# Turned probabilities copied inside the last masked maximum, and inverse sums repeated by GpSimd and turned, in an eight-core decoder layer

**Profiler page.** How to read it: one execution, slowest core, us unless ns; L and a number is a source line. 1 busy time by engine, 2 the same in 40 slices (tenths; PEclk the granted TensorE clock), 3 DMA queues, 4 the chain that set the end, 5 groups by cost and what they waited for, 6 DMA issues and landing times.

```text
span 159.2 us, 2882 instructions; the slowest of 8 cores (158.3 to 159.2 us)
## 1 busy us (share of the span) xinstructions
PE 152.8 (96%) x1099; PEld 133.9 (84%) x1099; DVE 119.0 (75%) x193; ACT 91.1 (57%) x222; POOL 4.5 (3%) x14
## 2 busy tenths in 40 slices
PE   7995999999999999999999999999999999999993
PEld 7852588898677798999898898898898999998992
DVE  1345145798798997976696996996997959998972
ACT  3104118968995903439387297297294864699110
POOL 2300000000000011000000000000000000000010
PEclk9999999999999999999999999999999999999999
DMA  5899999999999999999999989999998920000001
GB/s 169 89 342 314 373 287 325 337 348 344 340 299 317 354 342 298 285 304 365 328 317 358 342 278 375 324 334 323 354 333 278 263 80 6 0 0 0 0 4 66
DMA packets 10957, 40.60 MB, mean 255 GB/s; under 512 B 1344, under 2 KB 4672, under 8 KB 6976
## 3 DMA queue, kind: packets, MB, share of 16 engines
q1 hardware_dynamic: 10944, 40.42, 78.1%
HBM read 40.15 MB, written 0.26 MB: 254 GB/s over the span
## 4 chain that ended last, share of the span: by engine, by line
PE 84%; DMA 6%; DVE 4%; SPq 3%; issue 1%; DVEq 0%
PE psum L821 30%; PE psum L799 10%; PE psum L800 10%; PE psum L801 10%; DMA raw<-in_value 6%; PE psum L784 6%; PE psum L976 4%; PE psum L1014 4%; PE psum L809 2%; PE psum L869 2%; SPq L275 1%; PE psum L887 1%; DVE probsT L548 1%; DVE probs L540 1%; SPq L294 1%
## 5 line engine op out<-in xcount | busy, mean ns | idle before, releaser
L519 DVE TENSOR_TENSOR split_lo<-raw,split_hi 128x1024 fp32r<-128x1024 f32 x36 | 42.6, 1217 | 5.2 <-ACT split_hi L346 5.2
L346 ACT ACTIVATE split_hi<-raw 128x1024 fp32r<-128x1024 f32 x36 | 36.3, 1049 | 0.0
L821 PE MATMUL psum<-xT,raw 128*128 128x128 f32 x256 | 29.9, 275 | 0.0
L821 PEld LDWEIGHTS psum<-xT,raw 128*128 128x128 f32 x256 | 29.5, 192 | 0.3
L821 PE MATMUL psum<-ctx,raw 128*128 128x128 f32 x192 | 23.2, 276 | 0.0
L821 PEld LDWEIGHTS psum<-ctx,raw 128*128 128x128 f32 x192 | 22.3, 192 | 0.4 <-issue 0.3
L397 ACT ACTIVATE xprobs<-xprobs,xnmax 128x128 f32<-128x128 f32 x32 | 12.5, 391 | 17.1 <-DVE xnmax L568 17.1
L355 ACT ACTIVATE probs<-probs,nmax 128x128 f32<-128x128 f32 x32 | 12.4, 390 | 5.9 <-DVE nmax L542 5.8
L799 PE MATMUL psum<-split_hi,cT_hi 128*128 128x512 f32 x36 | 15.4, 428 | 0.0
L800 PE MATMUL psum<-split_lo,cT_hi 128*128 128x512 f32 x36 | 14.2, 395 | 0.0
L801 PE MATMUL psum<-split_hi,cT_lo 128*128 128x512 f32 x36 | 14.1, 393 | 0.0
(11 more groups left out here) (134 smaller groups left out, 242.2 us busy)
## 6 DMA issues: line engine op xcount, KB each, us to landing
raw<-in_query SPq DMA_DIRECT2D x8, 1024.0 KB, 11.9
raw<-in_out SPq DMA_DIRECT2D x8, 1024.0 KB, 10.5
raw<-in_key SPq DMA_DIRECT2D x7, 1024.0 KB, 14.0
raw<-in_value SPq DMA_DIRECT2D x7, 1024.0 KB, 13.7
pos<-in_pos SPq DMA_DIRECT2D x8, 256.0 KB, 12.2
raw<-in_own_q SPq DMA_DIRECT2D x4, 256.0 KB, 7.7
raw<-in_value SPq DMA_DIRECT2D x2, 512.0 KB, 10.4
raw<-in_key SPq DMA_DIRECT2D x2, 512.0 KB, 11.9
```

The lines of the kernel that those rows point to most:

```text
L346: nc.scalar.activation(half_of(split_hi, PLACE[m] % SPLIT, half), half_of(raw, slot(m), half), ACT.Copy).then_inc(s_hi, 1)
L519: nc.vector.tensor_tensor(half_of(split_lo, PLACE[m] % SPLIT, half), half_of(raw, slot(m), half), half_of(split_hi, PLACE[m] % SPLIT, half ...
L821: ins = nc.tensor.matmul(dst[:, h * P:(h + 1) * P], weights, rows[:, c, :], start=c == 0, stop=c == DC - 1)
```

**Starting point.**

| | us |
|---|---|
| three timed runs | 162.14, 182.93, 181.92 (median 181.92) |
| the profiled execution's own time | 160.97 |
| its span, first to last instruction, slowest core | 159.2 (cores 158.3 to 159.2) |
| TensorE busy in the span | 152.8 (96%) |
| VectorE busy | 119.0 (75%) |
| ScalarE busy | 91.1 (57%) |
| GpSimd busy | 4.5 (3%) |

**Computes.**

```python
x = x + own_attention(layernorm(x), w_qkv, w_o)          # 32 heads of 16, 8 key/value heads, rotary, causal
x = x + cross_attention(layernorm(x), ctx, mask, bias, ln_weight, w_q, w_k, w_v, w_out)   # 32 heads of 128
x = x + layernorm(x) @ (sum_k alphas[k] * bases[k]).T

# own attention, after the rotary step
scores = einsum('bhsd,bhtd->bhst', xq, keys) * scale
scores = where(causal, scores, -inf)
probs = softmax(scores, axis=-1)
out = einsum('bhst,bhtd->bhsd', probs, values)
out = out.transpose(0, 2, 1, 3).reshape(bs, seq, 512) @ w_o
```

**Patch.** The last head's masked maximum is cut into its add and its reduction, and the copy of the turned probabilities of head 5 is put between them. The reciprocal of the sums moves behind the first low half of `("value", 2)`. The turn of the sums, its copy to SBUF, and the product that spread the inverses are gone: GpSimd writes each inverse 16 times along the row into `norm`, and TensorE turns those 512 columns in four turns at step 11. The first high and low halves of `("own_out", 0)` also change place: the second high half now comes ahead of the copy of the attention rows on ScalarE, and the first low half ahead of their product with the inverses on VectorE.

```diff
@@ -328,9 +325,9 @@
                 nc.gpsimd.affine_select(causal[:], causal[:], [[-1, P]], ALU.is_ge, MASKED, base=0, channel_multiplier=1).then_inc(s_causal, 1)
                 pool.wait_ge(s_fill, 1)
                 power(rstd[:, 0:1], var_eps[:, 0:1], s_ln[0], 3, s_rstd[0])
-                pool.wait_ge(s_ident, 2)
                 pool.wait_ge(s_rturn, 1)
-                nc.gpsimd.tensor_copy(spread.rearrange("h (n i) -> h n i", i=HD), identF[0:SH, 0:SH].unsqueeze(2).to_broadcast([SH, SH, HD])).then_inc(s_heads, 1)
+                pool.wait_ge(s_rsum, 1)
+                nc.gpsimd.tensor_copy(norm[:].rearrange("p (h i) -> p h i", i=HD), rsum[:].unsqueeze(2).to_broadcast([P, SH, HD])).then_inc(s_repeated, 1)
                 power(rstd[:, 1:2], var_eps[:, 1:2], s_ln[1], 4, s_rstd[1])
                 power(rms[:], mean_square[:], s_ln[1], 7, s_rms)
                 power(rstd[:, 2:3], var_eps[:, 2:3], s_ln[2], 6, s_rstd[2])
@@ -450,10 +447,10 @@
                 values_out(2)
                 act.wait_ge(s_spread, 1)
                 nc.scalar.activation(attn[:], inversePS, ACT.Copy).then_inc(s_inverse, 1)
+                hi(("own_out", 0), 1)
                 for half, chunks in enumerate(HALF_CHUNKS):
                     act.wait_ge(s_attn, half + 1)
                     nc.scalar.activation(ownT_hi[:, chunks.start:chunks.stop].rearrange(flat), xT[:, chunks.start:chunks.stop].rearrange(flat), ACT.Copy).then_inc(s_ahi, 1)
-                hi(("own_out", 0), 1)
                 hi(("value", 4), 0)
                 hi(("value", 4), 1)
                 values_out(3)
@@ -531,15 +528,20 @@
 
                     nc.vector.scalar_tensor_tensor(dst, rows, rstd[:, 0:1], table.unsqueeze(1).to_broadcast([P, heads, table.shape[1]]), ALU.mult, ALU.mult).then_inc(done, 1)
 
-                def own_max(j):
-
+                def own_add(j):
                     dve.wait_ge(s_score, j // 2 + 1)
                     if j >= PROBS:
                         dve.wait_ge(s_pturn, j - PROBS + 1)
                     made = ownScorePS[j % 2].rearrange("p b (r k) -> p b r k", r=2)
                     nc.vector.tensor_tensor(probs[:, j % PROBS].rearrange("p (b r) k -> p b r k", b=2), made, causalF.unsqueeze(1).unsqueeze(1).to_broadcast([P, 2, 2, P]), ALU.add).then_inc(s_masked, 1)
+
+                def own_reduce(j):
                     dve.wait_ge(s_masked, j + 1)
                     nc.vector.tensor_reduce(nmax[:, j, :], probs[:, j % PROBS], axis=X, op=ALU.max, negate=True).then_inc(s_nmax, 1)
+
+                def own_max(j):
+                    own_add(j)
+                    own_reduce(j)
 
                 def own_probsT_out(j):
                     dve.wait_ge(s_pturn, j + 1)
@@ -669,24 +670,23 @@
                 own_max(6)
                 own_probsT_out(4)
                 lo(("value", 1), 1)
-                own_max(7)
+                own_add(7)
                 own_probsT_out(5)
+                own_reduce(7)
                 own_probsT_out(6)
+                lo(("value", 2), 0)
                 dve.wait_ge(s_exp, SKV)
-                nc.vector.reciprocal(rsum[:, 0:SH], osums[:].rearrange(flat)).then_inc(s_rsum, 1)
-                lo(("value", 2), 0)
+                nc.vector.reciprocal(rsum[:], osums[:].rearrange(flat)).then_inc(s_rsum, 1)
                 lo(("value", 2), 1)
                 own_probsT_out(7)
-                dve.wait_ge(s_sumturn, 1)
-                nc.vector.tensor_copy(rsumT[0:SH, :], sumsTurnPS[0:SH, 0:P]).then_inc(s_sumT, 1)
                 lo(("value", 3), 0)
                 lo(("value", 3), 1)
+                lo(("own_out", 0), 0)
                 own_attn_out()
                 for half, chunks in enumerate(HALF_CHUNKS):
                     dve.wait_ge(s_ahi, half + 1)
                     nc.vector.tensor_tensor(ownT_lo[:, chunks.start:chunks.stop].rearrange(flat), xT[:, chunks.start:chunks.stop].rearrange(flat),
                                             ownT_hi[:, chunks.start:chunks.stop].rearrange(flat).bitcast(F32), ALU.subtract).then_inc(s_alo, 1)
-                lo(("own_out", 0), 0)
                 lo(("own_out", 0), 1)
                 lo(("value", 4), 0)
                 lo(("value", 4), 1)
@@ -887,17 +887,9 @@
                             ins = nc.tensor.matmul(weighedPS[t * WIN:(t + 1) * WIN, c * P:(c + 1) * P], values, probsT[:, j % DC, r * P:(r + 1) * P], start=h == 0, stop=h == 1)
                     ins.then_inc(s_pv, 1)
 
-                def own_turn_sums():
-                    pe.wait_ge(s_rsum, 1)
-                    nc.tensor.transpose(sumsTurnPS[:, 0:P], rsum[:], identF).then_inc(s_sumturn, 1)
-
-                def own_spread_inverses():
-
-                    pe.wait_ge(s_sumT, 1)
-                    pe.wait_ge(s_heads, 1)
-                    for c in range(DC):
-                        ins = nc.tensor.matmul(inversePS[:, c * P:(c + 1) * P], spread[:, c * P:(c + 1) * P], rsumT[0:SH, :], start=True, stop=True)
-                    ins.then_inc(s_spread, 1)
+                def own_turn_inverses():
+                    pe.wait_ge(s_repeated, 1)
+                    turn(inversePS, norm).then_inc(s_spread, 1)
 
                 def own_output():
                     m = NUMBER[("own_out", 0)]
@@ -911,13 +903,11 @@
                     if s % 2 == 0 and s < SKV:
                         own_scores(s // 2)
                     if s == 11:
-                        own_spread_inverses()
+                        own_turn_inverses()
                     if s >= 5 and s % 2 == 1:
                         own_weigh((s - 5) // 2)
                     if 0 <= s - 2 < SKV:
                         own_turn_probs(s - 2)
-                    if s == 10:
-                        own_turn_sums()
 
                 def project_out(i, chunks):
 
```

More of the change, by code:

```diff
@@ L134, in decoder_layer @@
         nmax, osums = (sb(n, [P, SKV, REP], F32) for n in ("nmax", "osums"))
-        rsum, rsumT = (sb(n, [P, P], F32) for n in ("rsum", "rsumT"))
+        rsum = sb("rsum", [P, SH], F32)
         mask = sb("mask", [P, P], U8)
@@ L140, in decoder_layer @@
         lastT_hi, lastT_lo = head_hi[:, 0], head_lo[:, 0]
-        spread = norm[0:SH, :]
         alphas = sb("alphas", [P, NK, DC], F32)
@@ L180, in decoder_layer @@
         weighedPS = bank[7]
-        sumsTurnPS = bank[2]
         inversePS = bank[3]
@@ L214, in decoder_layer @@
             sem(n) for n in ("own_scores", "own_masked", "own_max", "own_exp", "own_probs_turned", "own_probsT_out", "own_weighed", "own_attn_out"))
-        s_heads, s_rsum, s_sumturn, s_sumT, s_spread, s_inverse = (
-            sem(n) for n in ("own_heads_spread", "own_sums_inverted", "own_sums_turned", "own_sumsT_out", "own_inverses_spread", "own_inverses_out"))
+        s_rsum, s_repeated, s_spread, s_inverse = (sem(n) for n in ("own_sums_inverted", "own_inverses_repeated", "own_inverses_turned", "own_inverses_out"))
         s_kTout, s_valout, s_qTout = (sem(n) for n in ("kT_out", "values_out", "qT_out"))
@@ L624, in _ @@
                 nc.vector.memset(vpad[:], 0.0).then_inc(s_pad, 1)
-                nc.vector.memset(rsum[:], 1.0).then_inc(s_pad, 1)
                 dve.wait_ge(s_x, 16)
@@ L641, in _ @@
                 nc.vector.tensor_tensor(krep[:], rot1k, rot2k, ALU.add).then_inc(s_krot, 1)
-                dve.wait_ge(s_pad, 2)
+                dve.wait_ge(s_pad, 1)
                 nc.vector.tensor_scalar(vpad[:, :, HD:2 * HD], own_v, rstd[:, 0:1], None, ALU.mult).then_inc(s_kvcopy, 1)
```

**Estimate beforehand.** The prediction took TensorE to bound this stretch: 0.75, 0.34 and perhaps 0.2 to 0.4 us put it 1.3 to 1.5 us ahead, of which about 1.1 stays. From about 161.6 us that gives 160.5 us, range 159.2 to 162.2.

**Outcome.** The edit saved 0.65% of the run time.

Ten executions of each kernel were timed on the same chip:

| | kernel before | changed kernel |
|---|---|---|
| lowest three, us | 161.99, 162.03, 162.14 | 160.92, 161.02, 161.50 |
| median of all ten, us | 182.08 | 181.40 |
| ratio, with its 95% interval | | 0.9935 [0.9905, 0.9964] |

A forecast was written before the change was run, and what follows sets the result against it.

The forecast's parts named there:

- about 1.1 us would reach the rest of the kernel: Residual add 1.1 us earlier; the normalisation behind it feeds the second turn of rows, so about 1.1 us passes on.
- nothing later takes it back: After this stretch nothing waits on a load, so TensorE's saving should stay up to the next chain of small steps.
- TensorE sets the end of the stretch: In the changed stretch the chain of waits runs through TensorE's products almost without a break.
- The three terms on TensorE: Three savings on TensorE's path in this stretch, together putting it 1.3 to 1.5 us ahead.
- 0.75 us of shorter products: Inverses on TensorE: four turns at 0.44 us replace the 1.08 us product and 0.11 us turn of sums.
- 0.34 us of idle: Seventh turn of probabilities: TensorE's wait for a copy behind the maximum's reduction goes, 0.34 us.
- 0.2 to 0.4 us for own_out's earlier low half: Output projection: first low half made ahead of the attention rows, so their projection starts perhaps 0.2 to 0.4 us sooner.
- GpSimd's copy, with about 2.5 us to spare, cost nothing: GpSimd's copy of the inverses: old one took 0.60 us, about 2.5 us before TensorE needs it; no cost charged.
- strongest way to the other side: GpSimd copy takes 2.4 us, holds up VectorE's low halves, TensorE waits about 2.2 us; about 163.0 us, no separate chance.
- put the residual add 1.1 us earlier: VectorE's add after four low halves: VectorE loses a 0.28 us copy and waits around it; 1.1 us earlier, not 1.5.
- let the later exponentials pass: Reordered last reduction delays the exponentials by about 0.6 us, but the last turn of probabilities has room for that.
- executions like the shorter one of the three times before: Whole kernel: earlier times were two near 182 us and one 162.14; only the latter kind was forecast, from about 161.6.

**Why the prediction was right on the gain and wrong on the time and on one cost.**

**The main cause.** The measured gain, about 1.05 us of 162, is what TensorE and VectorE both shed on the way to the output projection own_out, less a new collision with GpSimd. The larger part comes from the inverses: the four turns hold 0.44 us of TensorE's chain where the turn of the sums and the product held 1.19, and VectorE no longer waits for either. With this alone in the kernel before, own_out's first product, the residual add and the first query product each came 0.68 us sooner; with only the copy moved ahead of the reduction, 0.54 to 0.55 us. In the full change, counted on core 0 from the last own-score products, TensorE reached own_out 1.25 us sooner (15.61 against 16.86) and VectorE the residual add behind it 1.08 us sooner (18.96 against 20.04). Of the two VectorE now comes last: the turn of the rows normalised behind that add holds 0.64 us instead of 0.44, and the first query product comes 1.09 us sooner. All behind it takes the same 95.6 us.

In the kernel before, VectorE's chain up to the residual add held these two waits, here in its timeline on the slowest core:

```profile
47.75 0.28 DVE L681 COPY rsumT<-psum 32x128 f32<-32x128 f32 x1 [0.31 <-PE psum L892]
...
50.94 0.76 DVE L555 TENSOR_TENSOR xT<-psum,attn 128x256 f32<-128x256 f32 x2 [0.64 <-ACT attn L452]
```

It stood 0.31 us for the turned sums, worked 0.28 us on their copy, and stood 0.64 us for the spread inverses, which TensorE made and ScalarE copied: 1.23 us. With the copy of turned probabilities moved ahead it also passed that place 0.52 us sooner. Against these 1.75 us stand two new losses, a wait of 0.17 us for a high half and 0.44 us of collision with GpSimd. That leaves 1.14 us, and 1.08 was measured. The end of the stretch moved by the same amount as the residual add, within 0.02 us, in four of the six other kernels. In the two others, with the old way of the inverses put back and with the copy put back behind the maximum, TensorE came last, and the end fell back by 0.11 to 0.12 us against the add.

**The forecast that about 1.1 us would reach the rest of the kernel** was right: 1.09 us on the first query product. So was the claim that nothing later takes it back. That TensorE sets the end of the stretch holds less well: in the changed kernel its turn of rows waited about 0.2 us for VectorE.

**The three terms on TensorE** (0.75 us of shorter products, 0.34 us of idle, 0.2 to 0.4 us for own_out's earlier low half) were sized well. The old way of the inverses cost TensorE 0.70 to 0.76 us when it was put back, the turn of head 6 came 0.50 us sooner, and the order of own_out's halves was worth 0.33 us at own_out's start. TensorE was to be 1.3 to 1.5 us ahead there and was 1.25, because the wait for a low half that collided with GpSimd's copy cost it 0.28 us.

**The step of the mechanism that failed is that GpSimd's copy, with about 2.5 us to spare, cost nothing.** Its own length was right, 0.61 us against the 0.60 us of the old copy with a quarter of the partitions. What the prediction put at nothing in its sum is what the copy does to VectorE. In the changed kernel it starts within 0.03 us of the low half of a value matrix, and the two exclude each other: the half took 1.66 to 1.68 us on the cores where GpSimd came first, and on those where VectorE came first the half took 1.23 us and the copy 1.70. With the copy moved near the start of the kernel the half took 1.23 us on every core and the stretch was 25.0 us instead of 25.45. So 0.44 us of the gain is lost there. The prediction's strongest way to the other side had this very hold-up, but as a copy of 2.4 us with a TensorE wait of 2.2; it was 0.44 us on VectorE and 0.28 on TensorE at own_out. Its 163.0 us does not follow from its own terms either: 2.2 us on top of 160.5 make 162.7.

The Trainium skill, page "SBUF — State Buffer", section "Who interferes with whom", says that a VectorE instruction with two SBUF inputs contends with a GpSimd instruction that reads SBUF, and that whichever issues first holds the shared ports for its whole length while the other stands still. The trace agrees in both orders (0.61 beside 1.66 us, 1.23 beside 1.70). It also says that a VectorE instruction with at most one SBUF input, outside the modes that use two ports, does not contend; beside the end of GpSimd's copy the copy of turned probabilities out of PSUM kept its 0.68 us, which agrees too.

**Two errors cancelled.** The prediction put the residual add 1.1 us earlier because it credited VectorE's chain with too little: without the collision the add comes 1.53 us earlier (18.51 against 20.04). The 0.44 us that it did not charge for the collision made up the difference.

**The parts do not add up**, which the prediction took for granted. The copy moved alone brought 0.52 us and the turns alone 0.68; taken out of the full change one at a time they cost 0 and 0.19 us. The prediction let the later exponentials pass because the last turn of probabilities had room for them. That turn did, but ScalarE's next high half came later too, so VectorE waits 0.17 us for it and starts no longer clearly ahead of GpSimd; in return for 0.5 us the moved copy takes 0.61. The turns look cheap to undo because the collision goes with them: between kernels without it they are worth 0.64 us (25.65 against 25.01).

**The time, and the step that put it outside the range.** 160.5 us was forecast for executions like the shorter one of the three times before, from a start of 161.6 us. The three such executions of the changed kernel took 160.92 to 161.50 us, inside the range of 159.2 to 162.2; the start was set 0.4 us low or more, as those of before took 161.99 to 162.28. But forecasting for this kind alone is the step that failed on the time: seven of the ten executions took 181.18 to 182.51 us, with some cores at a granted clock of about 0.83, and the median was 181.40 us. Two of the three times before were near 182 us and had already pointed there.

**What to carry to other kernels.**

Before counting a GpSimd copy as free, look up what VectorE does in the same microsecond: if that has two inputs in SBUF, as the low halves here, one of the two waits, and a start a few hundredths of a microsecond sooner or later decided which. A cure to try is to place the copy beside a VectorE instruction that reads PSUM; only the end of GpSimd's copy was seen beside one here, and no run placed it so.

Where two engines run close behind each other, undoing one part of a change measures only what the others leave of it. To find the part that brings the gain, also put each one alone into the kernel before, and count from a point on the same core just ahead of the change: here that repeated to 0.05 us, where the whole kernel before scattered from 160.5 to 162.9 us. And look at which engine came last at the end of the stretch in each run: a figure can be met for another reason than the one forecast.

**What the hardware showed that was not expected.**

The same program fell on either side of the GpSimd collision from core to core of one execution: GpSimd first on four of the six cores compared, VectorE first on two. With own_out's old order put back it was seven to one. The starts of the two instructions differ by 0.03 us or less. As the time is that of the slowest core, a core that gets its half ahead of the copy helps only if it is that one; here cores 2 and 6 were not.
